# First input laid out partition by partition, variances cut into three steps, and new engine orders, in a patch-embedding, attention and channel-mix kernel

### What does this kernel compute?

```python
def reference(x, W, b, qk, ov, W_r, W_k, W_v, mu_r, mu_k):     # x: (64, 3, 224, 224)
    patches = ...                                             # (64, 196, 768), 16x16 patches of 3 channels
    h = einsum('npd,ed->npe', patches, W) + b + pos            # 196 tokens of 256 features
    n = layernorm(h)
    s = einsum('bsd,de,bte->bst', n, qk, n) / 16, causal mask
    h = h + einsum('bst,btd,de->bse', softmax(s), n, ov)
    n = layernorm(h)
    prev = n shifted by one token (zero first)
    r = sigmoid((mu_r * n + (1 - mu_r) * prev) @ W_r.T)
    k = (mu_k * n + (1 - mu_k) * prev) @ W_k.T
    return h + r * (square(relu(k)) @ W_v.T)
```

### Which lines change?

The array of the first input is laid out as (128 partitions, 6 chunks, row) in place of (6 chunks, 128 partitions, row). There are still six transfers with the same bytes and the same destinations. The six small VectorE operations of a variance (four for the first layer norm), which were one call, become three calls with other calls of the list between them; the operations themselves stay the same. The lists of all engines are ordered anew, many calls go to another engine, and the PSUM banks are assigned anew. In `ENGINES`, one letter stands for one call: v is VectorE, a ScalarE, g GpSimd.

```diff
@@ ENGINES
-    "x2_normal": "vvaaaavvaaaaaaaa", "first_high": "-vvaav", "wp_high": "vaavva", "wp_low": "gvvvvv",
-    "pat_high": "vaaaaaaaa", "pat_low": "vvvggvggg", "embed_T": "vaavvava", "ht_done": "vavaaava",
-    "z_high": "avavaaaa", "prev_r": "aaaavvaa", "prev_k": "aaaavvaa", "relu_done": "avaavvva",
-    "result_done": "gggvvggv", "ov_low": "v", "added": "vv", "w_high": "v-vva", "w_low": "g-vgv",
-    "h_high": "avavaava", "h_low": "vggvgvvg", "r_low": "ggvvvgvv", "k_low": "gggggvvv", "kk_low": "vvggvvvv",
+    "x2_normal": "vvvvaaaaaaaavvaa", "first_high": "-vavaa", "wp_high": "vvvavv", "wp_low": "vvgvvv",
+    "pat_high": "vaaavaaaa", "pat_low": "vvvggggvg", "embed_T": "aaavvvav", "ht_done": "vvaaaavv",
+    "z_high": "vvvaavaa", "prev_r": "aaaaaava", "prev_k": "aaaaaava", "relu_done": "avavaava",
+    "result_done": "ggvvvvvv", "ov_low": "g", "added": "gg", "w_high": "a-aav", "w_low": "g-vgg",
+    "h_high": "vvavvvav", "h_low": "vvgvvvvg", "r_low": "vggvggvv", "k_low": "vvvvgvvv", "kk_low": "gvvgvgvv",
@@ sync
-                sp.dma_start(first[:, n, :], head[n]).then_inc(first_came[n], 16)
+                sp.dma_start(first[:, n, :], head[:, n, :]).then_inc(first_came[n], 16)
@@ gpsimd
-            wp_low_part(pool, 0); hidden_low(pool, 0, 1); patches_low(pool, 2, 0); patches_low(pool, 2, 1); rstd_of_x(0)
-            patches_low(pool, 3, 0); rstd_of_x(1); weight_low_part(pool, 0); patches_low(pool, 3, 1); weight_low_part(pool, 3)
+            wp_low_part(pool, 2); chunk_sum(pool, 0); chunk_sum(pool, 1); patches_low(pool, 2, 0); patches_low(pool, 2, 1)
+            patches_low(pool, 2, 2); patches_low(pool, 3, 0); rstd_of_x(0); ov_low_part(pool); weight_low_part(pool, 0)
+            patches_low(pool, 3, 2); weight_low_part(pool, 3); weight_low_part(pool, 4); hidden_low(pool, 1, 0); rstd_of_x(1)
@@ scalar
-            patches_high(act, 1, 1); embedding(act, 0, 1); patches_high(act, 1, 2); hidden_high(act, 0, 0)
+            embedding(act, 0, 0); embedding(act, 0, 1); patches_high(act, 1, 1); patches_high(act, 1, 2)
@@ vector
-            def variance(a, v, stats, parts, made):
+            def variance_gap(a, v, stats, parts):
...
+            def variance_square(a, v, parts):
...
+            def variance(a, v, parts, made):
...
-            ht_part(dve, 0, 0); variance_x(0); embedding(dve, 1, 1); centre(0); patches_low(dve, 2, 2); centre(1)
+            statistics_x(0, 3); ht_part(dve, 0, 0); variance_gap_x(0); embedding(dve, 1, 1); patches_high(dve, 2, 1)
+            variance_square_x(0); centre(0); centre(1); variance_x(0); ov_high_part(dve); weight_low_part(dve, 2)
@@ tensor
-            embed(1, 0, 0); turn_h(0, 0); embed(1, 1, 0); turn_h(0, 1); embed(1, 0, 1); embed(1, 1, 1); embed(1, 2, 1)
-            mean_columns(0); mean_columns(1); embed(1, 2, 0); embed(2, 0, 1); embed(2, 0, 0, ht_done.done(0, 0)); turn_h(1, 0)
-            turn_h(1, 1); embed(2, 1, 0); embed(2, 2, 0); row_of_x(0); embed(2, 1, 1); embed(3, 0, 0); line_of_x(1)
+            embed(1, 0, 0); turn_h(0, 0); turn_h(0, 1); embed(1, 0, 1); embed(1, 1, 1); mean_columns(0); embed(1, 2, 1)
+            mean_columns(1); embed(1, 1, 0); embed(2, 0, 1); embed(1, 2, 0); embed(2, 0, 0, ht_done.done(0, 0))
+            embed(2, 1, 1); turn_h(1, 0); turn_h(1, 1); embed(2, 1, 0); embed(2, 2, 0); embed(3, 0, 0, (centring, 2))
```

More of the change, by code:

```diff
@@ L74 @@
 ENGINES = {
[L75 to L81, removed]
+    "x2_normal": "vvvvaaaaaaaavvaa", "first_high": "-vavaa", "first_low": "-vvvvv", "wp_high": "vvvavv", "wp_low": "vvgvvv",
+    "pat_high": "vaaavaaaa", "pat_low": "vvvggggvg", "embed_T": "aaavvvav", "ht_done": "vvaaaavv", "q_done": "aaaaavaa",
+    "p_normal": "avvaavvvaavvavav", "pt_done": "vvaavvaaaaaaaaaa", "z_high": "vvvaavaa", "prev_r": "aaaaaava",
+    "prev_k": "aaaaaava", "relu_done": "avavaava", "kk_done": "aaavaaaa", "result_done": "ggvvvvvv", "ov_high": "v",
+    "ov_low": "g", "added": "gg", "x_row_copied": "v", "x_line_copied": "vvv", "w_high": "a-aav", "w_low": "g-vgg",
+    "h_high": "vvavvvav", "h_low": "vvgvvvvg", "r_high": "avaaaaav", "r_low": "vggvggvv", "k_high": "aaaavaav",
+    "k_low": "vvvvgvvv", "kk_high": "vavavava", "kk_low": "gvvgvgvv",
 }
@@ L569, in _ @@
             pool.wait_ge(power_made, 1)
-            wp_low_part(pool, 0); hidden_low(pool, 0, 1); patches_low(pool, 2, 0); patches_low(pool, 2, 1); rstd_of_x(0)
-            patches_low(pool, 3, 0); rstd_of_x(1); weight_low_part(pool, 0); patches_low(pool, 3, 1); weight_low_part(pool, 3)
[L572 to L576, removed]
+            wp_low_part(pool, 2); chunk_sum(pool, 0); chunk_sum(pool, 1); patches_low(pool, 2, 0); patches_low(pool, 2, 1)
+            patches_low(pool, 2, 2); patches_low(pool, 3, 0); rstd_of_x(0); ov_low_part(pool); weight_low_part(pool, 0)
+            patches_low(pool, 3, 2); weight_low_part(pool, 3); weight_low_part(pool, 4); hidden_low(pool, 1, 0); rstd_of_x(1)
+            rstd_of_x(2); hidden_low(pool, 3, 1); rstd_of_x(3); rstd_of_y(0); rstd_of_y(1); kk_low_part(pool, 0, 0)
+            r_low_part(pool, 0, 1); rstd_of_y(2); r_low_part(pool, 1, 0); result(pool, 0, 0); rstd_of_y(3)
+            kk_low_part(pool, 1, 1); k_low_part(pool, 2, 0); r_low_part(pool, 2, 0); r_low_part(pool, 2, 1)
+            result(pool, 0, 1); kk_low_part(pool, 2, 1)
         @block.scalar
@@ L595, in _ @@
             act.activation(first_exp[:], first_exp[:], ACT.Exp)
-            wp_high_part(act, 1); wp_high_part(act, 2); first_high_part(act, 3); first_high_part(act, 4); wp_high_part(act, 5)
-            patches_high(act, 1, 1); embedding(act, 0, 1); patches_high(act, 1, 2); hidden_high(act, 0, 0)
-            patches_high(act, 2, 0); patches_high(act, 2, 1); ht_part(act, 0, 1); patches_high(act, 2, 2)
-            embedding(act, 1, 0); halve(act); weight_high_part(act, 4); patches_high(act, 3, 0); ht_part(act, 1, 1)
@@ L600, in _ @@
[L600 to L623, removed]
@@ L624, in _ @@
-            kk_high_part(act, 3, 0); tanh(3, 0); tanh(3, 1)
+            first_high_part(act, 2); wp_high_part(act, 3); first_high_part(act, 4); first_high_part(act, 5)
+            embedding(act, 0, 0); embedding(act, 0, 1); patches_high(act, 1, 1); patches_high(act, 1, 2)
+            patches_high(act, 2, 0); patches_high(act, 2, 2); embedding(act, 1, 0); patches_high(act, 3, 0)
+            weight_high_part(act, 0); weight_high_part(act, 2); weight_high_part(act, 3); patches_high(act, 3, 1)
@@ new lines, in _ @@
+            patches_high(act, 3, 2); ht_part(act, 1, 0); q_part(act, 0, 0); hidden_high(act, 1, 0); ht_part(act, 1, 1)
+            q_part(act, 0, 1); embedding(act, 3, 0); ht_part(act, 2, 0); ht_part(act, 2, 1); exponential(0, 0)
+            exponential(0, 1); exponential(0, 2); exponential(0, 3); q_part(act, 1, 0); normal(act, 0, 0); normal(act, 0, 3)
+            q_part(act, 1, 1); pt_part(act, 0, 2); pt_part(act, 0, 3); q_part(act, 2, 0); hidden_high(act, 3, 0)
+            exponential(1, 0); exponential(1, 1); exponential(1, 2); exponential(1, 3); exponential(2, 0); exponential(2, 1)
@@ new lines, in _ @@
+            normal(act, 1, 0); exponential(2, 2); exponential(2, 3); q_part(act, 3, 0); normal(act, 2, 0); normal(act, 2, 1)
+            pt_part(act, 1, 2); pt_part(act, 1, 3); q_part(act, 3, 1); pt_part(act, 2, 0); pt_part(act, 2, 1)
+            pt_part(act, 2, 2); pt_part(act, 2, 3); exponential(3, 0); exponential(3, 1); exponential(3, 2); exponential(3, 3)
+            normal(act, 3, 0); z_high_part(act, 1, 1); normal(act, 3, 2); z_high_part(act, 2, 0); pt_part(act, 3, 0)
+            pt_part(act, 3, 1); previous_r(act, 0, 0); previous_r(act, 0, 1); pt_part(act, 3, 2); pt_part(act, 3, 3)
@@ new lines, in _ @@
+            previous_k(act, 0, 0); previous_k(act, 0, 1); k_high_part(act, 0, 0); k_high_part(act, 0, 1)
+            r_high_part(act, 0, 0); z_high_part(act, 3, 0); z_high_part(act, 3, 1); relu(act, 0, 0); square(act, 0, 0)
+            x2_tokens(act, 1, 0); x2_tokens(act, 1, 1); x2_tokens(act, 1, 2); x2_tokens(act, 1, 3); square(act, 0, 1)
+            kk_high_part(act, 0, 1); previous_k(act, 1, 0); previous_k(act, 1, 1); previous_r(act, 1, 0)
+            previous_r(act, 1, 1); tanh(0, 0); k_high_part(act, 1, 0); k_high_part(act, 1, 1); tanh(0, 1)
@@ new lines, in _ @@
+            r_high_part(act, 1, 0); x2_tokens(act, 2, 0); x2_tokens(act, 2, 1); x2_tokens(act, 2, 2); x2_tokens(act, 2, 3)
+            relu(act, 1, 0); r_high_part(act, 1, 1); square(act, 1, 0); previous_k(act, 2, 0); previous_r(act, 2, 0)
+            previous_k(act, 2, 1); kk_high_part(act, 1, 1); previous_r(act, 2, 1); x2_tokens(act, 3, 2); x2_tokens(act, 3, 3)
+            tanh(1, 0); tanh(1, 1); k_high_part(act, 2, 1); r_high_part(act, 2, 0); r_high_part(act, 2, 1)
+            previous_k(act, 3, 1); previous_r(act, 3, 1); relu(act, 2, 0); square(act, 2, 0); relu(act, 2, 1)
@@ L626, in _ @@
```

(119 more changed lines are left out.)

36 lines of the change are left out of this document (removed), and 26 rows, old and new, of the table BANKS.

### What does the profiler show before the change?

How to read it: one execution, slowest core, us unless ns; L and a number is a source line. 1 busy time by engine, 2 the same in 40 slices (tenths; PEclk the granted TensorE clock), 3 DMA queues, 4 the chain that set the end, 5 groups by cost and what they waited for, 6 DMA issues and landing times. The chain is left out here.

```text
span 122.6 us, 2138 instructions; the slowest of 8 cores (121.6 to 122.6 us)
## 1 busy us (share of the span) xinstructions
PE 108.4 (88%) x671; PEld 101.2 (83%) x671; DVE 96.6 (79%) x269; ACT 66.7 (54%) x163; POOL 45.7 (37%) x50
## 2 busy tenths in 40 slices
PE   6948879992977999999999999998998979979970
PEld 6637769991966999999999999997987968969960
DVE  0179969999981393996764898999999798999961
ACT  4024082490333055289990189858479889495310
POOL 5200021946099861233000003336392558910070
PEclk9999999999999999999999999999999999999997
DMA  2999999930003000020200000000000002110133
GB/s 62 229 279 286 320 310 335 321 129 0 0 1 50 0 0 5 1 53 1 50 0 5 0 3 0 5 0 0 0 0 0 3 0 71 65 65 3 57 130 140
DMA packets 5170, 9.13 MB, mean 74 GB/s; under 512 B 514, under 2 KB 3368, under 8 KB 5160
## 3 DMA queue, kind: packets, MB, share of 16 engines
q1 hardware_dynamic: 5160, 9.01, 24.1%
HBM read 7.40 MB, written 1.61 MB: 73 GB/s over the span
## 5 line engine op out<-in xcount | busy, mean ns | idle before, releaser
L550 POOL TENSOR_TENSOR rstd_shift<-var_epsY,minus_half 98x4 f32<-98x4 f32 x4 | 5.0, 1258 | 23.2 <-DVE var_epsY L673 23.2
L496 POOL TENSOR_TENSOR gate<-gate,h2T 128x392 f32<-128x392 f32 x5 | 6.0, 1208 | 12.4 <-DVE gate L735 12.4
L279 POOL TENSOR_TENSOR hL<-hT,hH 128x392 fp32r<-128x392 f32 x4 | 4.2, 1058 | 16.9 <-DVE hH L273 11.9
L888 PE MATMUL bank<-hT,q 128*98 128x98 f32 (+1 forms) x64 | 9.7, 297 | 0.0
L909 PE MATMUL bank<-PT,ht 98*128 98x196 f32 (+1 forms) x64 | 9.5, 301 | 0.0
L909 PEld LDWEIGHTS bank<-PT,ht 98*128 98x128 f32 x64 | 9.3, 191 | 0.0
L888 PEld LDWEIGHTS bank<-hT,q 128*98 128x98 f32 x64 | 8.3, 166 | 0.2
L273 ACT ACTIVATE ht<-bank 98x512 f32<-98x512 f32 x5 | 2.9, 589 | 9.7 <-DVE statX L652 9.7
L545 POOL TENSOR_TENSOR rstd<-var_epsX,minus_half 98x4 f32<-98x4 f32 x4 | 4.9, 1224 | 8.5 <-DVE var_epsX L673 8.4
L780 PE MATMUL bank<-pat2H,WpH 128*128 128x392 f32 x16 | 6.0, 375 | 2.2 <-DVE pat2L L279 2.2
L584 ACT ACTIVATE P<-P,neg_max 98x98 f32<-98x98 f32 (+1 forms) x16 | 6.5, 412 | 2.2 <-DVE neg_max L702 2.1
(11 more groups left out here) (182 smaller groups left out, 382.9 us busy)
## 6 DMA issues: line engine op xcount, KB each, us to landing
pix<-in_x SPq DMA_DIRECT2D x6, 392.0 KB, 9.5
first<-in_first SPq DMA_DIRECT2D x6, 328.0 KB, 6.8
out<-gate SPq DMA_DIRECT2D x8, 196.0 KB, 1.9
first<-in_x SPq DMA_DIRECT2D x3, 392.0 KB, 8.5
row_x<-stored_line_x SPq DMA_DIRECT2D x3, 150.1 KB
qk<-in_attn_qk SPq DMA_DIRECT2D x1, 256.0 KB, 11.3
ov<-in_attn_ov SPq DMA_DIRECT2D x1, 256.0 KB, 11.7
first<-in_ffn_W_r SPq DMA_DIRECT2D x1, 256.0 KB, 8.5
```

The source lines that it names most:

```text
L496: eng.tensor_tensor(o, o, h2T[a][:, c, :], ALU.add).then_inc(result_done.sem(a, c), 1)
L550: pool.tensor_tensor(inverse, var_eps["Y"][a][:], minus_half[:], ALU.pow).then_inc(rstd_y.sem(a), 1)
L888: pe.matmul(bank("S", a, i)[0:TT, query_block(h)], q[a % Q_RING][:, c, qs], hT[a][:, c, ks], start=c == 0, stop=False)
```

### What were the times without the change?

| quantity | before |
|---|---|
| time, median of 3 runs | 125.08 us (124.86 to 125.58) |
| the profiled execution's own time | 124.7 us |
| its span (slowest core; the cores lie at 121.6 to 122.6) | 122.6 us |
| TensorE (PE) matmul busy | 108.4 us, 88% |
| VectorE (DVE) busy | 96.6 us, 79% |
| ScalarE (ACT) busy | 66.7 us, 54% |
| GpSimd (POOL) busy | 45.7 us, 37% |
| mean granted TensorE clock of the cores | 0.978 to 0.995 |
| first input, 6 transfers of 328 KB | 6.8 us each from issue to landing (median) |

### What happened to the run time?

The kernel now needs 2.4% more time.

The changed kernel took 127.99 us (median of 4 runs, 127.47 to 128.28), the kernel before 125.03 us beside it. The ratio is 1.0237, with a 95% interval of 1.0192 to 1.0282: it became slower by 2.4%, where 123.8 us had been forecast.

A forecast was written before the change was run, and what follows sets the result against it. TensorE was taken to bound the kernel wherever its operands are ready, and both VectorE and TensorE from 90 to 105 us. 125.1 - 3 + 1.7 gave about 123.8 us, range 121.9 to 125.9 us.

The forecast's parts named there:

- TensorE's gaps from 14.5 to 45 us: TensorE's idle time between 14.5 and 45 us, 4.8 us, of which about 3 us were expected back.
- GpSimd could take over subtractions: Early part: GpSimd takes pair 2's third-patch-group low part, in a run of four, towards the 3 us gain.
- the centring ahead of it: Before pair 2's third-patch-group low part on VectorE: said to hold up that 2.61 us subtraction; largest TensorE gap 2.17 us.
- the step of 1.82 us in the variance: A VectorE variance step that ran beside a GpSimd subtraction; a cut was said not to shorten it.
- cutting up the variances: VectorE's variance calls cut into parts: said to save little by itself, with no size given.
- the new layout: First input's loads up to 14.5 us: transfer sizes unchanged, DMA share 0.93 at 279 GB/s, nothing counted.
- added VectorE work in the channel mix: Later part, 90 to 105 us, bound by VectorE and TensorE: 2.5 us of work added, 1.7 us expected to show.
- five operations at 0.55 us: Three results and two low parts that VectorE takes over in the later part, counted as 2.5 us of work.
- The named way to a slower time: VectorE really bounds the channel mix, giving 126.4 us; chance of slower by over 0.5%: 0.26.

### Why was the prediction wrong?

The main cause of the measured 127.99 us is a VectorE operation shut out by GpSimd. The change set four GpSimd subtractions behind each other (output weights, query weights, pair 3's third patch group, key weights), all ready to run. On five of eight cores VectorE's subtraction for pair 3's second patch group (`pat1L`) came up just ahead of them. It took 7.3 us, where it takes 0.96 us undisturbed. TensorE stood still for 4.2 us in front of it. The granted clock then was 0.50 in place of 1.00, that is 1.2 in place of 2.4 GHz: for 6.6 to 6.8 us on three of these cores, where it fell during the wait, and for about 3.4 us on the other two, where it fell after the first products. On core 6 the stretch from 37.51 to 43.43 us held 15 products and 4 transposes. Without the 0.71 us of the transposes a product cost 0.35 us, where the same products follow each other at 0.18 us before the wait, so some 2.5 us were lost on the products. That core ended at 124.2 us, 4.6 to 5.2 us after the three cores that escaped (119.0 to 119.6).

The changed kernel with one wait added, that of GpSimd ahead of its chain for VectorE's subtraction, took 121.53 us: it went from a ratio of 1.0237 to one of 0.9747, a difference of 4.9% of 125 us, or 6.1 us. With that wait set two subtractions later the operation took 4.3 us, and the kernel 122.58 us. Not all of the 6.1 us need be this one operation's. With the early wait seven cores ended at 115.5 to 118.5 us, ahead of the three that had escaped in the changed kernel, and on these seven the halving of the last weights took 1.23 or 1.24 us, where GpSimd had held it up for 4.49 us on the three. The eighth, where it took 4.48 us, ended last, at 118.9 us. What each operation gave wasn't measured apart. The slowest core of the profiled execution, at 126.2 us, also had an early stretch of low clock, which is told below; with the old layout of the first input, where no core of the profiled execution had it, the changed kernel still took 127.17 us.

The prediction, point by point:

- That TensorE's gaps from 14.5 to 45 us could be won back, about 3 us of them: right on the cores that escaped. On one of them, core 0, TensorE's idle time up to 45 us went from 45 - 37.16 = 7.8 us in the kernel before to 45 - 40.22 = 4.8 us in the changed one, and to 45 - 42.43 = 2.6 us where GpSimd was made to wait. On the other cores the new wait took it back: 45 - 37.40 = 7.6 us on core 6, and half clock on top.
- That GpSimd could take over subtractions (a run of four, for pair 2 and pair 3's first patch group) at no cost for VectorE: this is the step that failed. The sum had a gain of 3 us for moving work to GpSimd and no term for what GpSimd's subtractions would hold up; the four behind that run, with the weights, held up VectorE for 7.3 us and TensorE for 4.2. The price stood in the row that was quoted for the gain. VectorE's low part of pair 2's third patch group took 2.61 us before the change; the prediction blamed the centring ahead of it. But that row is the duration of the operation itself, which is 0.96 to 0.98 us undisturbed. In the kernel before, a GpSimd subtraction ran from 27.76 to 29.71 us, and VectorE's ended at 27.93 + 2.61 = 30.54 us, again 0.83 us after GpSimd's. The same holds for the step of 1.82 us in the variance, whose like takes 0.15 to 0.17 us elsewhere; it began at 23.23 us and ended as GpSimd's subtraction did, at 25.0 us. The prediction saw GpSimd beside it and drew no conclusion for the calls that were to become neighbours of a longer chain. GpSimd's two rows in the kernel before:

```profile
23.13 1.90 POOL L279 TENSOR_TENSOR pat1L<-first,pat1H 128x784 fp32r<-128x784 f32 x1
...
27.76 1.95 POOL L279 TENSOR_TENSOR pat0L<-pix,pat0H 128x784 fp32r<-128x784 f32 x1 [1.41 <-ACT pat0H L273]
```

- That cutting up the variances saves little: nothing measured it by itself. A step of the cut variance still ran into a GpSimd subtraction, for 1.19 us on core 6, where its like takes 0.14 to 0.16.
- That the new layout counts for nothing: right, as far as can be told. With it alone the kernel before took 124.56 us beside 124.73 (ratio 0.9985, 0.9964 to 1.0007).
- That added VectorE work in the channel mix would show with 1.7 us: there is no sign of it. (Its five operations at 0.55 us are 2.75 us, not the 2.5 us that the sum took.) From 45 us to the end, TensorE was idle for 77.6 - 71.24 = 6.4 us on core 0 before, and for 74.0 - 68.19 = 5.8 us after, and for 5.8 us on core 6 as well. VectorE was busier there by 65.68 - 64.32 = 1.4 us on core 0, though less work was left for it, as TensorE had 455 matmuls to do past 45 us in place of 476. In the stretch from 90 to 105 us VectorE may bind: it rose from 13.67 to 14.62 us and TensorE fell from 13.53 to 12.96 on core 0. But from 75 to 90 us TensorE rose from 14.39 to 14.98. The division of work in this stage wasn't tried alone.
- The named way to a slower time, VectorE as the bound of the channel mix at 126.4 us: its direction came true, its mechanism did not, as the kernel with the early wait kept the whole channel mix and took 121.53 us.

The Trainium skill (SBUF — State Buffer, sections Who interferes with whom and Summary: rules for kernel authors) says that a VectorE instruction with two SBUF inputs contends with a GpSimd instruction that reads SBUF, and that the second to issue is blocked until the first finishes. The trace agrees that one of the two is held up: in the changed kernel, of VectorE's low part of the receptance weights and GpSimd's of pair 3's first patch group, it was VectorE's on core 6 (1.95 us, where it takes 0.68 us on core 0) and GpSimd's on core 0 (2.72 us, where it takes 2.15 us on core 6). The order of the recorded starts doesn't tell which: GpSimd's comes first on both cores, by 0.75 and 0.32 us. On how long it differs, and the measurement decides: on the five cores the wait of `pat1L` didn't end with one GpSimd instruction but with the last of the chain, though its record begins 0.93 us before the first of that chain (core 6). The same page counts `tensor_scalar` among the operations that can take the shared ports; the halving of the weights, which is one, was held up for 4.49 us, and that agrees.

The Trainium skill (TensorE: Matmul & The Clock Gate, section HAM oscillation — how this bites in real kernels) says that a wait for the operands that a DMA brings can throw TensorE back to its lower clock, so that the next tile starts cold. The rows of core 6 agree, for a wait on another engine: 1.00 before the wait of 4.22 us, 0.50 after it.

### What carries over to other kernels?

When work is moved to GpSimd, count the calls that stand behind each other there with nothing to wait for, and look at which VectorE operations come up in that time: those with two SBUF inputs, and those of a tensor and a scalar, may wait for the end of the chain, and one of them in front of TensorE is enough. A duration in the trace far above that of its like (2.61 against 0.98 us) is a wait in disguise; it doesn't show as idle time. A short wait of GpSimd for the very operation that it would shut out cost it about 0.1 us here and kept TensorE from waiting for that operation on all eight cores. When cores that run one program spread from 119.0 to 126.2 us, compare a core of either group first.
